# Mixer rows made in place in PSUM, and the masks of layer 1 moved behind them

## What was changed

- The output of half a mixer (8 channels) is formed with (channel, batch) on the 128 partitions and the position along the free axis, which is the layout of `hs`. Two neighbouring channels share a group of 32 output columns of TensorE: the left factor of each is 32 wide with 16 zeros, and the second matmul adds into the first one's PSUM. Four such groups make 128 partitions. There are 64 matmuls of 128 columns for each half, in place of 8.
- `m1` is set to zero once by GpSimd; the factors are formed by half.
- `h0`, its 16 stores and 2 loads go; ScalarE copies PSUM into `hs`.
- VectorE applies the first layer's mask, reading the sums from PSUM. GpSimd still applies the second layer's.
- The order: the second layer's mask sums come behind the first mixer rows on ScalarE, and its masks are applied later on GpSimd. ScalarE waits for the tables' DMA and no longer for VectorE's copy of the identity.

```diff
 PLACE = {
-    "mixer": (56, 90, 146, 176, 219, 300, 350, 420),
-    "sum_mask": (96, 170, 182, 194, 230, 267, 365, 380, 433, 449, 465, 481, 497, 513, 530, 592),
-    "mask_off": (154, 273, 294, 314, 334, 355, 391, 493, 712, 732, 753, 773, 814, 834, 855, 920),
-    "moments0": (123, 274, 636, 737),
-    "mixer_half": (491, 618),
-    "take_rows": (545, 661),
-    "gate_and_up": (984, 1123, 1196, 1327),
+    "empty_left": (0,),
+    "mixer": (54, 94, 141, 182, 221, 258, 315, 464),
+    "sum_mask": (94, 126, 229, 245, 282, 363, 376, 389, 618, 644, 657, 670, 721, 737, 754, 767),
+    "mask_first": (128, 168, 302, 342, 375, 438, 452, 543),
+    "mask_off": (840, 906, 929, 952, 974, 1006, 1074, 1112),
+    "moments0": (354, 418, 598, 805),
+    "mixer_half": (544, 716),
+    "take_rows": (586, 793),
+    "gate_and_up": (999, 1138, 1210, 1342),
...
+    def mask_first(k):
+
+        nc.vector.wait_ge(blocks, k + 1)
+        nc.vector.wait_ge(w_loaded[k], 16)
+        wv = chunk(k).rearrange("p (g i) -> p g i", i=BW)
+        nc.vector.scalar_tensor_tensor(out=wv, in0=bank(k).unsqueeze(2).to_broadcast([P, NG, BW]), scalar=0.0, in1=wv,
+                                       op0=ALU.is_gt, op1=ALU.mult).then_inc(masked[0], 1)
...
     def mask_off(k):
-        nc.gpsimd.wait_ge(on_ready, min(k, KC) + 1)
-        nc.gpsimd.wait_ge(w_loaded[k], 16)
-        wv = chunk(k).rearrange("p (g i) -> p g i", i=BW)
-        nc.gpsimd.tensor_tensor(wv, wv, on[:, k].unsqueeze(2).to_broadcast([P, NG, BW]), ALU.mult).then_inc(masked, 1)
+
+        nc.gpsimd.wait_ge(on_ready, 1)
+        nc.gpsimd.wait_ge(w_loaded[KC + k], 16)
+        wv = chunk(KC + k).rearrange("p (g i) -> p g i", i=BW)
+        nc.gpsimd.tensor_tensor(wv, wv, on[:, k].unsqueeze(2).to_broadcast([P, NG, BW]), ALU.mult).then_inc(masked[1], 1)
...
-    def store(masks_summed):
-
-
-        store_half(nc.sync, 0)
-        masks_summed()
-        for half in range(2):
-            nc.sync.wait_ge(k_stored[half], 16 * NA)
-            nc.sync.dma_start(hs[:, TXT_TILES + half], h0[half * P:(half + 1) * P, :]).then_inc(h_loaded[half], 16)
-
-    def store_half(queue, half):
-
-        h0v = h0.rearrange("(h c) (a b) -> c h a b", h=HCH, a=NA)
-        queue.wait_ge(k_taken, half + 1)
-        for a in range(NA):
-            queue.dma_start(h0v[:, channels(half), a, :], ev[a * B:(a + 1) * B, channels(half)]).then_inc(k_stored[half], 16)
...
+        v.wait_ge(e2_made, 1)
+        v.wait_ge(m1_empty, 1)
+        for half in range(2):
+            mine = [slice(HCH // 2 * half + r, HCH // 2 * (half + 1), 2) for r in range(2)]
+            place = [m1[:, mine[r], :, B * r:B * (r + 1)] for r in range(2)]
+            factors = lambda c, a: (c.unsqueeze(2).to_broadcast([P, HCH // 4, NA, B]), a.unsqueeze(3).to_broadcast([P, HCH // 4, NA, B]))
+            for r in range(2):
+                v.tensor_tensor(place[r], *factors(U[:, mine[r]], X[:, mine[r]]), ALU.mult)
+                last = v.tensor_tensor(m2[:, mine[r]], *factors(V[:, mine[r]], Y[:, mine[r]]), ALU.mult)
+            last.then_inc(m2_ready, 1)
+            v.wait_ge(m2_ready, half + 1)
+            for r in range(2):
+                last = v.tensor_tensor(place[r], place[r], m2[:, mine[r]], ALU.add)
+            last.then_inc(m1_ready, 1)
...
-        nc.scalar.activation(ev[:, channels(half)], ps[half], ACT.Copy).then_inc(k_taken, 1)
+        nc.scalar.activation(hs[:, TXT_TILES + half], ps[half], ACT.Copy).then_inc(k_taken, 1)
...
     def product(half):
-        nc.tensor.wait_ge(e2_made, 1)
-        nc.tensor.wait_ge(m1_ready, 1)
-        for h in range(HCH)[channels(half)]:
-            last = nc.tensor.matmul(ps[half][:, h % (HCH // 2)], m1[:, h].rearrange("p a c -> p (a c)"), e2[:, h], start=True, stop=True)
+        nc.tensor.wait_ge(m1_ready, half + 1)
+        for a in range(NA):
+            for r in range(2):
+                for g in range(HCH // 4):
+                    h = HCH // 2 * half + 2 * g + r
+                    last = nc.tensor.matmul(ps[half][2 * B * g:2 * B * (g + 1), a * NB:(a + 1) * NB], m1[:, h, a], e2[:, h], start=(r == 0), stop=(r == 1))
         last.then_inc(k_done, 1)
...
-            mix["store"](lambda: sp.wait_ge(prep["summed"], TOK_ROWS // P))
+            sp.wait_ge(mix["k_taken"], TOK_ROWS // P)
             sp.wait_ge(prep["spread"], 2 * KC)
...
-                        dve.wait_ge(mix["h_loaded"][t - TXT_TILES], 16)
+                        dve.wait_ge(mix["k_taken"], t - TXT_TILES + 1)
```

More of the change, by code:

```diff
@@ L127 @@
 PLACE = {
-    "mixer": (56, 90, 146, 176, 219, 300, 350, 420),
-    "take_tables": (89,),
-    "sum_mask": (96, 170, 182, 194, 230, 267, 365, 380, 433, 449, 465, 481, 497, 513, 530, 592),
-    "spread_sum": (108, 242, 245, 248, 251, 279, 377, 392, 445, 461, 477, 493, 509, 525, 542, 604),
-    "sum_blocks": (112, 246, 251, 280, 284, 298, 381, 396, 613),
-    "moments0": (123, 274, 636, 737),
-    "position_turns": (124,),
-    "switch": (144, 270, 272, 295, 298, 348, 388, 490, 656),
-    "inverse_root0": (144, 376, 657, 804),
@@ L149 @@
-    "take_rows": (545, 661),
[L150 to L158, removed]
-    "gate_and_up": (984, 1123, 1196, 1327),
-    "scale_gate_up": (1026, 1165, 1266, 1393),
@@ new lines @@
+    "mixer": (54, 94, 141, 182, 221, 258, 315, 464),
+    "sum_mask": (94, 126, 229, 245, 282, 363, 376, 389, 618, 644, 657, 670, 721, 737, 754, 767),
+    "spread_sum": (107, 139, 242, 258, 360, 415, 419, 422, 694, 697, 701, 717, 734, 750, 804, 807),
+    "sum_blocks": (112, 144, 246, 263, 364, 428, 433, 476, 828),
+    "mask_first": (128, 168, 302, 342, 375, 438, 452, 543),
+    "position_turns": (143,),
+    "block_sines": (205,),
+    "position_sines": (262,),
+    "position_exps": (295,),
@@ new lines @@
+    "moments0": (354, 418, 598, 805),
+    "inverse_root0": (376, 440, 619, 826),
+    "block_factors": (388,),
+    "right_factors": (394,),
+    "normalise0": (402, 450, 631, 856),
+    "load_ffn": (403,),
+    "turn_rows0": (416, 517, 656, 904),
+    "copy_rows0": (429, 529, 683, 916),
+    "projection0": (441, 481, 584, 620, 670, 756, 792, 832, 868, 928, 964, 1052, 1088),
+    "mixer_half": (544, 716),
+    "take_tables": (545,),
+    "take_rows": (586, 793),
+    "add_projection0": (656, 717, 904, 1124),
@@ new lines @@
+    "moments1": (670, 730, 968, 1137),
+    "inverse_root1": (691, 763, 996, 1158),
+    "normalise_ffn": (704, 780, 1008, 1170),
+    "smooth": (718, 862, 1029, 1184),
+    "amax_and_scales": (764, 918, 1074, 1229),
+    "to_integers": (811, 955, 1112, 1266),
+    "switch": (834,),
+    "mask_off": (840, 906, 929, 952, 974, 1006, 1074, 1112),
+    "turn_quantised": (915, 1040, 1178, 1313),
+    "copy_turned": (954, 1056, 1195, 1326),
+    "gate_and_up": (999, 1138, 1210, 1342),
+    "scale_gate_up": (1040, 1180, 1281, 1388),
@@ new lines @@
+    "silu": (1057, 1198, 1312, 1413),
+    "gate_times_up": (1096, 1228, 1320, 1444),
+    "clip": (1113, 1266, 1341, 1462),
+    "smooth_inter": (1134, 1277, 1366, 1491),
+    "amax_inter": (1158, 1296, 1408, 1526),
+    "to_integers_inter": (1182, 1319, 1424, 1552),
+    "turn_inter": (1251, 1382, 1444, 1596),
+    "copy_turned_inter": (1276, 1404, 1450, 1620),
+    "down_product": (1282, 1410, 1456, 1638),
+    "scale_down": (1311, 1433, 1512, 1677),
+    "add_ffn": (1336, 1460, 1527, 1691),
@@ new lines @@
+    "moments2": (1368, 1492, 1560, 1729),
+    "inverse_root2": (1389, 1514, 1588, 1755),
+    "normalise2": (1400, 1524, 1599, 1766),
+    "add_bias": (1414, 1558, 1613, 1781),
+    "turn_rows2": (1432, 1550, 1660, 1824),
+    "copy_rows2": (1444, 1567, 1672, 1849),
+    "projection2": (1478, 1514, 1561, 1602, 1672, 1717, 1752, 1788, 1835, 1882, 1918, 1964, 2000),
+    "bend0": (1500, 1540, 1807, 1894),
+    "limit0": (1540, 1580, 1823, 1924),
+    "bend1": (1578, 1612, 1860, 1945),
+    "limit1": (1600, 1625, 1905, 1964),
@@ L194 @@
+    "bend2": (1624, 1645, 1926, 1994),
+    "add_projection2": (1644, 1790, 1872, 2036),
+    "limit2": (1657, 1690, 1944, 2007),
+    "bend3": (1684, 1711, 1964, 2027),
+    "limit3": (1710, 1770, 1983, 2070),
+    "times_absmax": (1730, 1812, 2004, 2090),
+    "moments3": (1750, 1803, 1884, 2050),
+    "inverse_root3": (1771, 1836, 1906, 2071),
+    "normalise3": (1836, 1906, 1981, 2082),
+    "turn_rows3": (1870, 1953, 2036, 2096),
+    "copy_rows3": (1883, 1976, 2048, 2108),
 }
@@ L334, in masked_weight_tasks @@
     NG = D // BW
-    ITEMS, GROUPS = 2 * KC, KC + 1
-    on, sums, part = take([ITEMS, NG]), take([ITEMS]), part.rearrange("p (k g) -> p k g", g=NG)
+    ITEMS = 2 * KC
+    on, sums, part = take([KC, NG]), take([ITEMS]), part.rearrange("p (k g) -> p k g", g=NG)
     mask_loaded = [sem(f"mask_loaded{i}") for i in range(ITEMS)]
     w_loaded = [sem(f"mask_w_loaded{i}") for i in range(ITEMS)]
-    summed, spread, blocks, on_ready, masked = (sem("mask_" + n) for n in ("summed", "spread", "blocks", "on_ready", "masked"))
```

(73 more changed lines are left out.)

## What the kernel has to compute

```python
def _L0_tok_ref(log_dt, Lambda, W, L):           # the mixer: 16 x 128 rows of 1024
    dt = jnp.exp(log_dt)
    dt_Lambda = dt[:, None, 0] * Lambda[None, :, 0] + 1j * (dt[:, None, 1] * Lambda[None, :, 1])
    ...
    Wc = Wc * num * _reciprocal(den * Lam, EPS)
    P = dt_Lambda[..., None] * pos - P_max[..., None]
    K = jnp.einsum('chn,hnl->chl', Wc, jnp.exp(P))
    return K.real.astype(jnp.float32)

h = _L0_tok_ref(log_dt, Lambda, x, 1024)
h = jnp.concatenate([h, txt], axis=1)
h = h + _L0_attn_ref(_layernorm(h), weight0, mask0)    # weight kept where a 32 x 32 block of its mask has any one
h = h + _L0_ffn_ref(_layernorm(h), ...)                # int8-like gate, up and down products
h = h + _L1_attn_ref(_layernorm(h), mask1, weight1, bias1)
h = h + _L1_ffn_ref(_layernorm(h), codes, absmax, ...) # 4-bit codes to weights, 2752 hidden, plus low rank
```

## The kernel as it stood

| | |
|---|---|
| median of 3 runs | 539.17 us (538.41 to 544.56) |
| the profiled execution | 538.13 us, span of its slowest core 536.3 us |
| spans of the eight cores | 530.8 to 536.3 us |
| TensorE busy | 425.7 us, 79% of the span |
| VectorE / ScalarE / GpSimd busy | 331.8 / 301.0 / 200.2 us |
| moved by DMA | 77.05 MB |
| granted TensorE clock, mean | 0.944 of full speed on the slowest core |

### Its profile

How to read it: one execution, slowest core, us unless ns; L and a number is a source line. 1 busy time by engine, 2 the same in 40 slices (tenths; PEclk the granted TensorE clock), 3 DMA queues, 4 the chain that set the end, 5 groups by cost and what they waited for, 6 DMA issues and landing times.

```text
span 536.3 us, 4518 instructions; the slowest of 8 cores (530.8 to 536.3 us)
## 1 busy us (share of the span) xinstructions
PE 425.7 (79%) x1500; PEld 230.2 (43%) x1500; DVE 331.8 (62%) x447; ACT 301.0 (56%) x366; POOL 200.2 (37%) x127
## 2 busy tenths in 40 slices
PE   0034933039986999974999999999899999999996
PEld 0022422024533445432545555555445555555553
DVE  4689320072578877772689999998999954430000
ACT  0894460014654464443599989897999953421000
POOL 0155100069546759232035545454444522231000
PEclk9999977559999999995999999999999999999999
DMA  5999999670000002254999999889799962000000
GB/s 139 332 306 262 254 240 240 126 194 2 0 1 1 0 0 57 58 136 95 252 264 234 249 252 254 217 201 223 185 237 218 225 154 58 16 1 16 16 17 16
DMA packets 28200, 77.05 MB, mean 144 GB/s; under 512 B 4336, under 2 KB 9840, under 8 KB 28096
## 3 DMA queue, kind: packets, MB, share of 16 engines
q1 hardware_dynamic: 24416, 73.09, 52.7%
q0 software_dynamic: 2608, 3.15, 4.4%
q10 hardware_dynamic: 1152, 0.52, 0.3%
HBM read 77.16 MB, written 2.73 MB: 149 GB/s over the span
## 4 chain that ended last, share of the span: by engine, by line
PE 48%; DMA 2%; SPq 1%; issue 1%; ACT 0%
PE nf_acc L1279 23%; PE nf_acc L1262 21%; PE nf_acc L1297 3%; DMA nf_x<-in_dlb 2%; PE nf_acc L1284 1%; PE nf_acc L1266 1%; SPq L262 0%; SPq L271 0%; PE nf_acc L1288 0%; ACT nf_o L1209 0%; ACT nf_x L1202 0%; ACT nf_lb L1185 0%
## 5 line engine op out<-in xcount | busy, mean ns | idle before, releaser
L305 DVE SCALAR_TENSOR_TENSOR nf_work<-nf_codes,nf_work 128x1024 f32<-128x1024 int32 (+1 forms) x126 | 141.3, 1172 | 32.2 <-ACT nf_work L291 32.0
L291 ACT ACTIVATE nf_work<-nf_work,offs 128x1024 f32<-128x1024 f32 (+1 forms) x126 | 126.4, 1062 | 4.2 <-DVE nf_work L305 3.4
L1262 PE MATMUL nf_acc<-w_gu,w_attn 128*128 128x410 f32 x256 | 90.9, 507 | 0.9 <-ACT nf_x L1202 0.9
L316 POOL TENSOR_TENSOR w_attn<-w_attn,un_pool 128x1024 f32<-128x1024 f32 (+1 forms) x20 | 46.1, 2303 | 78.0 <-DVE w_attn L305 78.0
L1262 PEld LDWEIGHTS nf_acc<-w_gu,w_attn 128*128 128x128 f32 x256 | 48.2, 189 | 40.1 <-issue 39.8
L1279 PE MATMUL nf_acc<-nf_x,un_pool 128*128 128x410 f32 x176 | 62.1, 507 | 0.0
L1279 PE MATMUL nf_acc<-nf_x,w_attn 128*128 128x410 f32 x176 | 62.1, 507 | 0.0
L1055 PE MATMUL ly_pO<-w_attn,ly_xnt 128*128 128x512 f32 x128 | 57.8, 610 | 1.5 <-ACT ly_xnt L882 1.5
L291 ACT ACTIVATE nf_work<-nf_codes,offs 128x1024 f32<-128x1024 int32 (+1 forms) x42 | 45.8, 1091 | 5.6 <-DMA nf_codes<-in_codes 5.2
L1209 ACT ACTIVATE nf_o<-nf_acc,bd 128x410 f32<-128x410 f32 x8 | 4.8, 602 | 77.8 <-PE nf_acc L1288 77.8
L749 DVE BATCH_NORM_STATS2 ly_st<-hs 128x6 f32<-128x512 f32 x32 | 20.5, 682 | 41.3 <-DMA hs<-h 39.8
(11 more groups left out here) (182 smaller groups left out, 578.3 us busy)
## 6 DMA issues: line engine op xcount, KB each, us to landing
nf_codes<-in_codes SPq DMA_DIRECT2D x34, 512.0 KB, 12.0
un_pool<-in_absmax SPq DMA_DIRECT2D x50, 256.0 KB, 6.8
w_attn<-in_aw SPq DMA_DIRECT2D x16, 512.0 KB, 20.1
nf_absmax<-in_absmax SPq DMA_DIRECT2D x26, 256.0 KB, 7.0
w_attn<-in_am SPq DMA_DIRECT2D x8, 512.0 KB, 26.2
nf_codes<-in_codes SPq DMA_DIRECT2D x8, 384.0 KB, 6.7
w_gu<-in_am SPq DMA_DIRECT2D x4, 512.0 KB, 19.7
un_pool<-in_codes SPq DMA_DIRECT2D x4, 512.0 KB, 7.5
```

Source lines behind the costliest of these rows:

```text
L291: nc.scalar.activation(work[:, 0:n], (codes if i == 0 else work)[:, 0:n], ACT.Prelu, scale=scale, bias=offs[:, i:i + 1], alpha=leak).then_ ...
L305: nc.vector.scalar_tensor_tensor(out=(slots[u % len(slots)] if last else work)[:, 0:n], in0=codes[:, 0:n], scalar=offset, in1=work[:, 0:n] ...
L316: nc.gpsimd.tensor_tensor(top, top, absmax[:, 0:n], ALU.mult).then_inc(unpacked, 1)
L1262: mm(y, w[:, k * P:(k + 1) * P], xt[:, k], start=(k == 0), stop=False)
```

## Timing with the edit

The edit saved 6.7% of the run time.

The changed kernel takes 505.36 us (median of 4 runs, 500.74 to 509.17) where the kernel before takes 538.79 us (median of 4 runs) on the same chip: 33.4 us less. The ratio is 0.9329, with a 95% interval of 0.9216 to 0.9443. The profiled execution took 500.74 us.

What follows compares the result with a forecast made beforehand. The prediction took the layer part ahead of NF4 as bound by the wait for the mixer rows' memory trip: up to 37 us saved, 8 us given back, 29 us net, NF4 near 222 us. It forecast 510 us, range 501 to 523 us.

Steps and rivals of the forecast that it cites:

- The hole as the bound: Ahead of NF4, tile 2's first norm waits for the mixer rows' load until 110.5 us; VectorE idles 39.9 us for it.
- When the rows are ready: In the mixer, left factors end near 67 us and rows stand in their tile near 73 us, saving up to 37 us.
- the eight masks of the first layer on VectorE: Ahead of the left factors, at most 1.9 us each, 15 us in all, half expected in VectorE's idle time.
- The matmuls of a half: On TensorE in the mixer, a half's 64 narrow matmuls cost about 2 us more than before.
- What is given back: Between rows and NF4, full DMA engines, later layer 1 weights and GpSimd's late masks give back 8 us.
- The order: On ScalarE, layer 1's mask sums stand behind the mixer rows, so its weights are asked for later; within the 8 us.
- The strongest rival: Layer 1's weights land near 140 us, GpSimd's masks delay norms; NF4 starts at 257 us, total 545 us; no separate chance.

## Looking back

### Why the prediction was right

The forecast was 510 us with 501 to 523 us; the time is 505.36 us. Before, the mixer's rows went out to memory and back, and the layer part waited for them in a hole. The main cause of the gain is that this trip is gone. With the rows formed in place and nothing else changed, the kernel takes 509.36 us against 537.12 us, 0.9479 of it, while the whole change brings 0.9329; with the whole change and only the trip put back, it takes 0.9894, and the NF4 stage (the last part of the kernel, which the change does not touch) starts 28.9 us later than without it. Three of the forecast's steps were off, though: it took too much for the masks, took as lost behind late weights what was lost elsewhere, and missed what the order brings. That the total came near is in part luck. Rows of the kernel before, to compare with:

```profile
58.72 2.02 PE L601 MATMUL ly_pO<-un_pool 128*128 128x128 f32 x16 [0.62 <-DVE un_pool L559]
...
73.81 1.00 ACT L579 ACTIVATE un_pool<-ly_pO 128x1024 f32<-128x1024 f32 x1
...
77.51 14.61 SPq L448 DMA_DIRECT2D h<-un_pool  x8
...
117.77 15.81 PE L1055 MATMUL ly_pO<-w_attn,ly_xnt 128*128 128x512 f32 x32 [1.21 <-ACT ly_xnt L882]
...
142.61 1.89 PE L1072 MATMUL ly_pO<-w_gu,ly_qgT 128*128 128x512 f16 x8
```

- **The hole as the bound.** The forecast said that the layer part waits for a load of the mixer's rows until 110.5 us, while from 80 to 100 us VectorE and GpSimd do nothing. This held: without the load VectorE begins the first norm of tile 2 (the first tile of mixer rows) at 64.75 us, and TensorE works 18.99 of the 20 us from 80 to 100 us, where it worked 5.03 us. The NF4 stage itself kept its length (284.5 us, before 285.4 us). One reading was off: the 81.5 us that the forecast gives for the rows' wait in ScalarE's order is the copy of half 1; that of half 0, which tile 2 waits for, starts at 73.81 us, and its stores are issued from 77.51 us. TensorE's clock is no second cause of any size behind the hole: it was granted half the full clock from 100 to 120 us before and all of it after, but from the first matmul of tile 2's projection to the first gate-and-up matmul the two kernels take 24.84 us (142.61 - 117.77) and 24.52 us (107.64 - 83.12).
- **When the rows are ready.** The left factors, of which TensorE forms the rows, were forecast near 67 us and the rows near 73 us, so 37 us saved. The factors ended at 58.46 us and the norm began at 64.75 us, 45.8 us earlier than before. The 6 us from the factors to the rows came out (64.72 - 58.46 us); the term that was mis-sized is the eight masks of the first layer on VectorE: "15 us in all, half of which I expect in its idle time". They took 1.22 us each, 9.7 us in all; VectorE idled 8.9 us for the sums ahead of them, and the factors ended no later than before (58.57 us). With GpSimd doing those masks the kernel took 505.16 us, which these runs cannot tell from 505.36 us.
- **The matmuls of a half.** About 2 us more was forecast for the 64 narrow matmuls of a half, priced by a row of the text rows' narrow projection; half 0 took 3.70 us in place of 2.02 us. That row holds 32 matmuls of 256 columns and not 64, since the trace counts f32 matmuls twice. By luck the columns are as many as in 64 matmuls of 128, so the price came out right.
- **What is given back.** Here the mechanism was wrong, and the size right by luck. The forecast took 8 us for layer 1's (the second layer's) weights, which come late and hold up GpSimd's masks and the norms behind them. The start of the norm moved by 45.8 us and that of the NF4 stage by 36.4 us (250.94 - 214.52), so 9.4 us were given back. But GpSimd waited for no weight, and from the first gate-and-up matmul to NF4 the changed kernel takes 106.9 us (214.52 - 107.64), before 108.3 us (250.94 - 142.61): nothing is lost there. It is lost ahead of the projection of tile 2. Its input is copied by 72.72 us, and its first matmul starts at 83.12 us, 34.7 us earlier than the 117.77 us of before. Between the two TensorE is at the text rows' narrow projection (3.66 us) and at the mixer's second half (2.36 and 2.18 us), and stands still for 3.16 us in the middle of it. Before, such work was done by 85.0 us, in the hole, where it cost nothing. That this order of TensorE's work is the bound there is read from the trace; no run changed it.
- **The order.** The forecast saw only a cost in summing layer 1's masks behind the rows. The new order as a whole brings some us: the kernel with nothing but the rows formed in place takes 0.9479 of the time before (0.9436 to 0.9521) and starts NF4 at 217.4 us; the changed kernel with GpSimd applying the first layer's masks, which differs from it mainly in the order, takes 0.9377 (0.9321 to 0.9432) and starts NF4 at 212.5 us, 4.9 us earlier. Which move within the order does it was not run.

The strongest rival, an NF4 stage that starts at 257 us because layer 1's weights land only near 140 us, did not come about. GpSimd's first mask of layer 1 started at 92.29 us and its last at 117.17 us.

### What to carry to other kernels

A short transfer through memory is priced by what the DMA engines already hold when it is issued, and twice where a store must land before its load: here 1 MB out and back cost 29 us, though the first half's stores were issued as soon as its rows were there. The load could follow the stores after 14.5 us where the engines were full, and after 1.8 us where they were less so. If the matmul can write its output in the layout that the next step reads, even with zeros in the factors and eight times as many matmuls, it can be worth it: 1.7 us more of TensorE for the first half stood against that. When a hole is closed, look at what was done in it for nothing: in this trace that work moved onto the path, and it, not the weights that were feared, set what was given back.

### What the runs showed of the hardware

- **A pause of TensorE that no wait explains.** In the changed kernel TensorE stops in the middle of the mixer's second half for 3.16 us, and waits for nothing that the profile shows ("issue"). All eight cores stop at the same matmul, for 0.56 to 3.16 us. With the rows formed in place and nothing else changed, the pause falls in another group, the narrow projection; four cores show it there, for 0.39 to 3.12 us (3.06 us on the slowest core), and the other four less than 0.1 us. In both kernels, and in the changed one with the first layer's masks on GpSimd (0.63 to 1.35 us on all eight cores), it comes after the same number of recorded matmuls, 343 since the start. The line of the timeline with only the rows formed in place:

```profile
81.22 4.47 PE L1033 MATMUL ly_pO<-w_attn,ly_xnt 128*32 128x256 f32 x43 [3.06 <-issue]
```

  With the trip through memory put back there is no such pause at that count, which TensorE reaches between 100 and 105 us, some us after it had idled for 23.66 us; the DMA engines were nearly full then too (share 0.98 from 100 to 104 us on the slowest core). The kernel before reaches it between 162 and 169 us, without a pause. This fits a fetch of instructions by a DMA that is late in full engines, unless TensorE has stood idle shortly before, but no run tested it. The Trainium skill, page "Runtime: NRT & Kernel Launch", section "Instruction fetch mechanics", says that the sequencer fetches its instructions in blocks by a DMA queue of its own, and that the cost of crossing a block is "mostly hidden". The constant count agrees with fetching in blocks; if the pause is such a fetch, up to 3.16 us in the open does not agree with hidden, in this stretch of full DMA engines (share 1.03 to 1.07 over the eight cores of the changed kernel, 72 to 84 us).
- **A small store that lands late.** In the kernel before, stores of 64 KB took 20.4 us in the median from issue to landing on SyncE's queue, and 14.2 us on ScalarE's. With the trip put into the changed kernel again, they took 5.5 us in the median of both halves, which hides two cases: the last of the first half's was issued at 68.33 us and the load that waits for it at 84.03 us, 15.7 us later, at a DMA share of 1.06 (70 to 84 us); for the second half it was 2.2 us (109.63 to 111.85 us), at 0.52 (110 to 112 us). The Trainium skill, page "DMA: Bandwidth & Descriptors", section "Anatomy of one DMA — SWDGE (gpsimd) path", gives another path of issue a fixed cost of about 2.0 us and then bytes by rate; an estimate from that page for such a store is 2.2 us. The second half's last store agrees with it, though on another path. For the first half the measurement decides: with engines at a share above one, the wait behind other transfers is most of the time.
